# First-layer context: both halves of v in one product, added by row halves, and a new order of the first loads

**Profiler page.** The page is one execution under the profiler, slowest core; times in us unless marked ns, Lnnn a source line. Parts: engine busy times, 40 slices in busy tenths (PEclk is TensorE's granted clock), DMA queues, the critical chain, the costliest instruction groups (busy, mean ns, idle before and its releaser), DMA issues.

```text
span 1109.4 us, 21330 instructions
## 1 busy us (share of the span) xinstructions
PE 1047.2 (94%) x7339; PEld 958.0 (86%) x7339; DVE 840.2 (76%) x1696; ACT 675.8 (61%) x1899; POOL 518.8 (47%) x634
## 2 busy tenths in 40 slices
PE   7678999899899799999999999999999999999997
PEld 6568789789778688888899999999999999899997
DVE  6587787887767668887777777778777777777776
ACT  3676666766665445555666666666666666555554
POOL 5474775675685000007844444443444443588200
PEclk9899999999999999999999999999999999999999
DMA  6836756756764286624544564445545543333130
GB/s 210 233 109 203 184 164 204 205 166 205 188 206 149 91 253 179 220 82 157 173 139 140 157 193 152 148 135 159 161 140 177 154 157 99 109 102 93 65 115 19
DMA packets 140778, 171.85 MB, mean 155 GB/s; under 512 B 11264, under 2 KB 103808, under 8 KB 139776
## 3 DMA queue, kind: packets, MB, share of 16 engines
q1 hardware_dynamic: 137312, 161.96, 48.4%
q0 software_dynamic: 3072, 8.39, 2.4%
q10 hardware_dynamic: 288, 0.13, 0.0%
HBM read 122.01 MB, written 48.43 MB: 154 GB/s over the span
## 4 chain that ended last, share of the span: by engine, by line
PE 62%; DVE 15%; POOL 7%; DMA 6%; ACT 5%; issue 3%; SPq 2%; DVEq 0%; POOLq 0%; ACTq 0%
PE ps_m L1712 26%; PE ps_s L1712 9%; PE ps_t L1712 7%; PE ps_b L1712 4%; DMA d_w_head<-parts 3%; POOL d_xs L1341 3%; PE ps_t L1867 2%; PE ps_c L1867 2%; PE ps_c L1712 2%; ACT probs L510 2%; DVE neg_max L800 2%; PE ps_b L858 2%; DMA d_q_scr<-sT 2%; DVE pT L804 1%; PE ps_m L858 1%
## 5 line engine op out<-in xcount | busy, mean ns | idle before, releaser
L1712 PE MATMUL ps_m<-xTa,w_qk 128*128 128x512 f32 x768 | 199.0, 398 | 4.2 <-DVE v L1528 1.6
L1459 ACT ACTIVATE probs_a<-ps_s,neg_max_a 128x256 f32<-128x256 f32 x256 | 117.8, 472 | 139.6 <-DVE neg_max_a L1676 139.6
L1712 PEld LDWEIGHTS ps_m<-xTa,w_qk 128*128 128x128 f32 x768 | 136.8, 188 | 34.7 <-issue 5.4
L510 ACT ACTIVATE probs<-ps_s,neg_max 128x128 f32<-128x128 f32 (+1 forms) x256 | 104.7, 420 | 59.4 <-DVE neg_max L800 58.1
L1676 DVE TENSOR_REDUCE neg_max_a<-ps_s 128x2 f32<-128x512 f32 x128 | 87.8, 690 | 43.3 <-PE ps_s L1712 41.7
L1358 POOL CAST we_down<-raw_down_e 128x256 fp32r<-128x256 f32 x47 | 18.7, 397 | 207.8 <-DMA raw_down_e<-in_we_down 207.8
L1712 PE MATMUL ps_m<-w_v,xTa 128*128 128x256 f32 x768 | 106.1, 288 | 0.0
L1712 PE MATMUL ps_s<-kTa,qTa 128*128 128x256 f32 x768 | 102.9, 283 | 0.3 <-DVE kTa L1498 0.2
L1712 PE MATMUL ps_t<-pTa,v 128*128 128x256 f32 x762 | 102.8, 284 | 0.0
L1712 PEld LDWEIGHTS ps_s<-kTa,qTa 128*128 128x128 f32 x768 | 96.7, 192 | 1.0 <-DVE kTa L1498 0.7
L1712 PEld LDWEIGHTS ps_t<-pTa,v 128*128 128x128 f32 x762 | 96.2, 191 | 0.1
(11 more groups left out here) (261 smaller groups left out, 2793.9 us busy)
## 6 DMA issues: line engine op xcount, KB each, us to landing
w_qk<-d_w_head SPq DMA_DIRECT2D x64, 512.0 KB, 3.9
raw_up<-in_we_up SPq DMA_DIRECT2D x47, 352.0 KB, 3.6
d_w_head<-parts SPq DMA_DIRECT2D x128, 128.0 KB, 2.8
raw_down_e<-in_we_down SPq DMA_DIRECT2D x47, 256.0 KB, 2.9
codes<-in_w_codes SPq DMA_DIRECT2D x64, 128.0 KB
q<-d_q_scr SPq DMA_DIRECT2D x28, 256.0 KB, 5.6
scales<-in_w_scales SPq DMA_DIRECT2D x48, 128.0 KB
d_xs<-zeros SPq DMA_DIRECT2D x16, 384.0 KB, 6.0
```

Source lines behind the costliest of these rows:

```text
L510: last = act.activation(probs[:, g % 3, a * w:(a + 1) * w], ps_s[g % 2][:, a * w:(a + 1) * w], ACT.Exp, bias=neg_max[:, g % 2, a:a + 1], s ...
L1459: last = act.activation(probs[:, s, t, :], ps_s[s][:, t * SEQ:(t + 1) * SEQ], ACT.Exp, bias=neg_max[:, s, t:t + 1], scale=1.0, accum_out=s ...
L1712: last = pe.matmul(out, lhs[i], rhs[j], start=start and n == 0, stop=stop and n == 2, skip_group_check=True)
```

**Starting point.**

- median of 3 runs: 1109.38 us (1107.54 to 1109.59)
- the profiled execution: 1111.17 us, span 1109.4 us, mean granted clock 0.995
- busy share of the span: TensorE 94%, VectorE 76%, ScalarE 61%, GpSimd 47%
- first layer, 60 to 340 us: busy: TensorE 254.9 us, VectorE 220.5, ScalarE 183.6, GpSimd 184.9 of 280
- start, 20 to 35 us: busy: TensorE 8.1 us, VectorE 6.6, ScalarE 3.1, GpSimd 8.6 of 15; granted clock 0.83
- longest single wait of TensorE: 6.2 us at L914, for the reload of q
- waits of TensorE for VectorE's pT (L804): 20.5 us in 28 waits

**Task.**

```python
x = L0_attn_x                                   # [8, 256, 256]
xn = layernorm(x)
qkv = xn @ Wqkv_w.T + Wqkv_b                    # q: 256, k: 16, v: 16
scores = einsum('bqhd,bkd->bhqk', q, k) / 4     # causal mask
attn = softmax(scores)
ctx = einsum('bhqk,bkd->bqhd', attn, v)         # [b, q, 16, 16]
x = x + ctx.reshape(8, 256, 256) @ out_w.T + out_b + ffn0(xn)
x = x + attention1(layernorm(x)) + experts1(layernorm(x))
```

**Patch.** A block's product of v's high part with the high probabilities and that of v's low part with them become one: the strip holds v twice and its low half between, 64 columns apart, so that one window of 128 columns has a head's v in one half of the rows and its low half in the other. Heads 0 to 3 and 4 to 7 of a group write to the left and to the right half of the PSUM bank. ScalarE copies the row halves with the low parts, crossing them over, and VectorE adds the row halves with the high parts; the next block's context waits for these additions (c_taken). At the start the stores of q go sequence by sequence, the first reload comes before the first weight store, the second reload and the next x move into the loop, the prepared scales go out on the load queue ahead of the gate weights, and the late weights are converted from step 9 (LATE_AT 8) instead of step 6.

```diff
--- before.py
+++ after.py
@@ -56,6 +56,9 @@
 
     QW = D + P + HD0
     V_AT = P - HD0
+    HALF = P // 2
+    LEFT = HALF - HD0
+    BOTH = TP * 3 * HALF + LEFT
     def sb(name, shape, dt=F32):
         return nc.alloc_sbuf_tensor(name, shape, dt)
 
@@ -110,7 +113,10 @@
     assert nc.sbuf_base <= region_heads + 4 * HEADS0 * PAIR
     nc.sbuf_base = region_heads + 4 * HEADS0 * PAIR
     x_in = sb("x_in", [P, 2, TP, D])
-    v_wide = sb("v_wide", [P, 2 * TP * P + V_AT], R32)
+    v_all = sb("v_all", [P, BOTH + TP * P + V_AT], R32)
+    v_both, v_high = v_all[:, 0:BOTH], v_all[:, BOTH:]
+    v_slots = v_both[:, 0:TP * 3 * HALF].rearrange("p (t a n) -> p t a n", a=3, n=HALF)[:, :, :, LEFT:]
+    v_alone = v_high[:, 0:TP * P].rearrange("p (t n) -> p t n", n=P)[:, :, V_AT:]
     region_stage = nc.sbuf_base
     hT = [sb(f"hT{i}", [P, len(HT), PAIR], R32) for i in range(2)]
     region_probs = nc.sbuf_base
@@ -260,7 +266,7 @@
     late_parts = [(raw_o[:], [w[:] for w in w_o]), (raw_s2[:], [w[:] for w in w_s2]),
                   (raw_gw[:], [w_gate1[:, :, i * EXPERTS:(i + 1) * EXPERTS] for i in range(2)]),
                   *[(raw_s13[:, c, :], [w[:, c, :] for w in w_s13]) for c in range(DC)]]
-    OUT_WEIGHTS, LATE_AT, LATE_LOADS = 1, 5, 6
+    OUT_WEIGHTS, LATE_AT, LATE_LOADS = 1, 8, 6
 
     own = sem("dve_own")
     x_half, x_got = sem("x_half"), sem("x_got")
@@ -273,6 +279,7 @@
     var_ok = sem("var_ok")
     zero_ok = sem("zero_ok")
     q3_rest = sem("q3_rest")
+    c_taken = sem("c_taken")
     cleared = sem("cleared")
     rstd_ok = sem("rstd_ok")
     ln_done = sem("ln_done")
@@ -336,13 +343,16 @@
         def load_x(p):
             sp.dma_start(x_in[:, p % 2, :, :], dram["x"].rearrange("(u t p) n -> u p t n", t=TP, p=P)[p]).then_inc(x_got, 16)
 
+        def store_rows(s, c):
+            sp.dma_start(dram["q_scr"][s, c].rearrange("i p t -> p i t"),
+                         q_both[:, :, c, s * SEQ:(s + 1) * SEQ].bitcast(F32)).then_inc(q_out[s], 16)
+
         def store_q(p, c):
             sp.wait_ge(item_done.sem, item_done.at(0, number["q", p, c] + 1))
             if p:
                 sp.wait_ge(q3_got[1], 64 * p)
             for s in range(2):
-                sp.dma_start(dram["q_scr"][s, c].rearrange("i p t -> p i t"),
-                             q_both[:, :, c, s * SEQ:(s + 1) * SEQ].bitcast(F32)).then_inc(q_out[s], 16)
+                store_rows(s, c)
 
         def load_q(p, s):
             sp.wait_ge(q_out[s], 16 * DC * (p + 1))
@@ -377,6 +387,9 @@
                 .then_inc(landed, 16)
         for dst, name, landed in ((raw_qkv, "w_qkv", qkv_in), (small, "small", qkv_in), (raw_gate, "w_gate", gate_up_in),
                                   (raw_up, "w_up", gate_up_in)):
+            if name == "w_gate":
+                sp.wait_ge(scaled, 1)
+                sp.dma_start(every_scale(dram["q_scales"]), q_scales[:]).then_inc(scales_out, 16)
             sp.dma_start(dst[:], dram[name]).then_inc(landed, 16)
         sp.dma_start(ob[:], dram["out_b"].partition_broadcast(P)).then_inc(ob_in, 16)
         sp.wait_ge(scales_out, 16)
@@ -384,17 +397,18 @@
             load_chunk(n)
         for i in range(2):
             sp.sem_inc(w_out[i].sem, 32)
-        for c in range(DC):
-            store_q(0, c)
+        for s in range(2):
+            for c in range(DC):
+                sp.wait_ge(item_done.sem, item_done.at(0, number["q", 0, c] + 1))
+                store_rows(s, c)
+        load_q(0, 0)
         chunk(0)
-        load_q(0, 0)
-        load_q(0, 1)
-        chunk(1)
         late_loads = [(raw_down, "w_down"), (raw_o, "w_o"), (raw_s2, "w_s2"), (raw_gw, "w_gw"), (raw_s13, "w_s13")]
         for dst, name in late_loads:
             sp.dma_start(dst[:], dram[name]).then_inc(late_in, 16)
+            if name == "w_o":
+                chunk(1)
         sp.dma_start(s_down[:], dram["s_down"].rearrange("(a n) -> a n", a=1).partition_broadcast(P)).then_inc(late_in, 16)
-        load_x(1)
         sp.wait_ge(zero_ok, 1)
         for g in range(ALL):
             p, n = divmod(g, NU)
@@ -404,10 +418,11 @@
                 load_q(p + 1, 0)
             if chunk_of(p, n) is not None and p * CHUNKS + chunk_of(p, n) >= 2:
                 chunk(p * CHUNKS + chunk_of(p, n))
-            if n == 2 and p:
+            if n == (2 if p else 0):
                 load_q(p, 1)
-            if n == 5 and 0 < p < TURNS - 1:
-                sp.wait_ge(x1_ok.sem, x1_ok.at(0, TP * p))
+            if n == (5 if p else 3) and p < TURNS - 1:
+                if p:
+                    sp.wait_ge(x1_ok.sem, x1_ok.at(0, TP * p))
                 load_x(p + 1)
             if n == 8 and p:
                 store_normed(p - 1)
@@ -423,6 +438,9 @@
             sp.wait_ge(w_out[i].sem, w_out[i].at(TURNS * CHUNKS // 2, 0))
         return store_normed, store_logits, store_sum
 
+    def every_scale(t):
+        return t.rearrange("a b (c n) -> (a b c) n", n=P)
+
     def gpsimd(pool):
         pool.memset(zeros[:], 0.0).then_inc(zero_ok, 1)
         pool.memset(ident[:], 0.0).then_inc(filled, 1)
@@ -433,7 +451,7 @@
                            pattern=[[-1, P]], channel_multiplier=1).then_inc(const_ok, 1)
         pool.affine_select(out=mask_f[:], in_=mask_f[:], compare_op=ALU.is_ge, fill=MASKED, base=0,
                            pattern=[[-1, P]], channel_multiplier=1).then_inc(const_ok, 1)
-        for padded in (k3[:], v_wide[:]):
+        for padded in (k3[:], v_all[:]):
             pool.memset(padded.bitcast(F32), 0.0).then_inc(pads_zero, 1)
         pool.memset(w_gate1[:].bitcast(F32), 0.0).then_inc(pads_zero, 1)
         roots = [0]
@@ -563,12 +581,9 @@
             if kind == "ffn":
                 ffn_parts(item)
 
-        every_scale = lambda t: t.rearrange("a b (c n) -> (a b c) n", n=P)
         act.dma_start(q_scales[:], every_scale(dram["w_scales"][0])).then_inc(scales_in, 16)
         act.wait_ge(scales_in, 16)
         act.activation(q_scales[:], q_scales[:], ACT.Copy, scale=HD1 ** -0.5).then_inc(scaled, 1)
-        act.wait_ge(scaled, 1)
-        act.dma_start(every_scale(dram["q_scales"]), q_scales[:]).then_inc(scales_out, 16)
         act.wait_ge(qkv_in, 32)
         for raw, (high, _), scale in qkv_parts:
             act.activation(high, raw, ACT.Copy, scale=scale).then_inc(qkv_high, 1)
@@ -603,7 +618,8 @@
                 act.wait_ge(pv_ok.sem, pv_ok.at(0, p * NU + group_end[i] + 1))
                 if p or i:
                     act.wait_ge(item_done.sem, item_done.at(0, number[ctx_before(p, i)] + 1))
-                act.activation(ctx_raw[:], ps_c[:, 0:D], ACT.Copy).then_inc(item_act.sem, 1)
+                act.activation(ctx_raw[HALF:P, :], ps_c[0:HALF, D:2 * D], ACT.Copy)
+                act.activation(ctx_raw[0:HALF, :], ps_c[HALF:P, 0:D], ACT.Copy).then_inc(item_act.sem, 1)
             for item in late[g]:
                 kind, p, i = item
                 if kind == "norm":
@@ -726,10 +742,10 @@
             by_part = out[:, SEQ:SEQ + 4 * HD0].rearrange("p (t i d) -> p i t d", t=2, i=2)
             link(dve.tensor_tensor(vf[:, s], by_part[:, 0], bv, ALU.add))
             link(dve.tensor_tensor(vf[:, s], vf[:, s], by_part[:, 1], ALU.add))
-            v_high, v_low = (v_wide[:, i * TP * P:(i + 1) * TP * P].rearrange("p (t n) -> p t n", n=P)[:, 2 * s:2 * s + 2, V_AT:]
-                             for i in range(2))
-            link(dve.tensor_copy(v_high, vf[:, s]))
-            dve.tensor_tensor(v_low, vf[:, s], v_high.bitcast(F32), ALU.subtract).then_inc(item_done.sem, 1)
+            own = slice(2 * s, 2 * s + 2)
+            link(dve.tensor_copy(v_alone[:, own], vf[:, s]))
+            dve.tensor_tensor(v_slots[:, own, 1], vf[:, s], v_alone[:, own].bitcast(F32), ALU.subtract)
+            dve.tensor_copy(v_slots[:, own, 0:3:2], vf[:, s].unsqueeze(2).to_broadcast([P, 2, 2, HD0])).then_inc(item_done.sem, 1)
 
         def early_item(item):
             kind, p, i = item
@@ -744,10 +760,13 @@
 
         def context(item):
             _, p, i = item
-            dve.wait_ge(item_full.sem, item_full.at(0, number[item] + 1))
             dve.wait_ge(item_act.sem, item_act.at(0, act_number[item] + 1))
             if p or i:
                 dve.wait_ge(ctx_low.sem, ctx_low.at(0, TP * p + i))
+            for rows, at in ((slice(0, HALF), 0), (slice(HALF, P), D)):
+                dve.tensor_tensor(ctx_raw[rows, :], ctx_raw[rows, :], ps_c[rows, at:at + D], ALU.add).then_inc(c_taken, 1)
+            dve.wait_ge(c_taken, 2 * (TP * p + i + 1))
+            dve.wait_ge(item_full.sem, item_full.at(0, number[item] + 1))
             dve.tensor_tensor(ctx_f[:], bank(item)[:, 0:D], ctx_raw[:], ALU.mult).then_inc(item_done.sem, 1)
 
         def residual(item):
@@ -929,17 +948,17 @@
             p, s, t, j, nj = units[g]
             pe.wait_ge(t_low.sem, t_low.at(0, g + 1))
             if j == 0 and (p or s or t):
```

(14 more changed lines are left out.)

**Effect.** New time over old: 1.0145, so slower.

| | before | after |
|---|---|---|
| median | 1109.49 us | 1125.55 us |
| ratio | 1 | 1.0145 (95% interval 1.0124 to 1.0165) |
| span of the profiled execution | 1109.4 us | 1125.9 us |
| last drain of ps_c in the first layer begins | 371.7 us | 385.0 us |
| TensorE busy | 1047.2 us | 1040.5 us |

The account below looks back on a forecast made before the run. The prediction held that no engine alone bounds the first layer, TensorE coming nearest. It summed 11 - 7 + 4 = 8 us less, giving 1101 us with a range of 1091 to 1109.

Parts of the forecast that it names:

- Half of the 22.5 us that TensorE saves would reach the end, 11 us: First layer: one of three products leaves each of 192 context blocks, TensorE issues 22.5 us less, 11 us reach the end.
- A third of the 21 us added to VectorE and ScalarE would count, 7 us: First-layer contexts: second ScalarE copy, two VectorE additions and wider copy of v add 21 us; 7 us should count.
- Cutting the rows in halves: Drain of 16 contexts: a half-row ScalarE copy priced at 0.38 us like 128 rows, each VectorE addition about 0.42 us.
- The next context's wait for the additions: First layer: the next context now waits for VectorE's additions; named beside the 21 us of added work, without its own size.
- The start would give 4 us: Kernel start: needed half of q stored first, no weight store ahead of its reload, other half's reload later: 4 us off.
- The strongest way to the other side: First layer and start: VectorE carries the steps, additions count fully, TensorE's saving is lost: 1116 us; any slower outcome 0.10.
- 2 us for a later start: Kernel start, within the slower case: gate weights that now load behind the scales cost 2 us.

**Why the prediction was wrong.**

The measured change is 16 us slower, where 8 us faster was forecast. The main cause is the additional work of VectorE at the drain of each context: two additions of 0.42 us for each of 16 blocks, 13.3 us of records. With these additions and TensorE's wait for them taken out of the changed kernel, the loss fell from 16.1 to 4.4 us; with two VectorE operations of the same size and that wait put into the kernel before, it took 9.3 us more. A shorter wait of TensorE for VectorE, put in without any work, moved the time by no measurable amount.

- **Half of the 22.5 us that TensorE saves would reach the end, 11 us.** This step failed. With the third product left out and nothing else changed the kernel took 1110.12 us, 0.13% more than before and not less. The products had stood, at least in part, in time in which TensorE would have waited for VectorE anyhow: its wait for pT, the transposed probabilities that VectorE splits, rose from 20.5 to 28.3 us. That TensorE was busy for 91% of the time between 60 and 340 us told how long its records were, not that the steps waited for it.
- **A third of the 21 us added to VectorE and ScalarE would count, 7 us.** The mechanism was right and the size was not. The whole drain put alone into the kernel before, its copies, additions and wait, cost 1.23%, 13.6 us. That is about 70% of the added records (13.4 us of VectorE and 6.1 us of ScalarE) instead of a third. In every step the row maximum, the exponentials, the transposes and the split of the probabilities follow each other across engines, and two of these are VectorE's. In one drain of the changed kernel the next maximum, 0.60 us, stands behind the two copies, the two additions, the product and two more operations of VectorE. With VectorE's added operations and their wait alone, ScalarE waited 69.3 us for the row maxima in the first 480 us instead of 58.1 us. VectorE is busy for 79% and still its place in the order sets the steps.
- **Cutting the rows in halves.** The prediction priced an addition of 64 rows like the operation on 128 rows, and this was right: 0.419 against 0.416 us on VectorE, 0.38 against 0.38 us on ScalarE. The Trainium skill, in "VectorE: DVE Perf Modes" under "Why `tensor_reduce` can't reduce along partition axis", describes the 128 lanes as independent pipelines that stream along the free dimension. The trace agrees on VectorE: half the rows, the same time.
- **The next context's wait for the additions.** It was listed as a cost and it shows as 8.9 us in the changed kernel, yet it isn't the main cause. With a wait for VectorE's product alone put into the kernel before, 3.0 us of waiting appeared and the time stayed (ratio 1.0013, interval 0.9998 to 1.0027). With the new drain put in, but its two VectorE operations made to read SBUF alone so that TensorE need not wait for them, the time did not fall: 1125.54 us, where the drain with the wait took 1121.82 us. These operations took 19.5 us there instead of 13.4 us, so the price of the wait itself stays open. TensorE then waited 31.3 us for pT, where with the drain as it is it waited 19.6 us for pT and 8.1 us for these operations: the wait had only moved.
- **The start would give 4 us.** This failed too. The new order of loads alone took 1109.31 us against 1108.78 us. The first scores did start 3.5 us sooner in the changed kernel, but GpSimd then waited 12.35 us for a weight store and TensorE 4.9 us for GpSimd, and TensorE's granted clock, which had fallen shortly before that wait, was 0.53 around it. The gain was given back at the first output projection, 45 us after it was made.
- **The strongest way to the other side** was that VectorE carries the steps, so that the additions count in full and TensorE's saving is lost in waiting. In the main this is what happened, though the additions with their wait counted for 9.3 to 11.6 us of their 13.3. The forecast gave any slower outcome a chance of 0.10 and this one a time of 1116 us. Its own terms, 13 us of additions and 2 us for a later start, come to about 1124 us, near the 1125.55 us measured; that they come so near is luck in part, since no later start showed.

Each put alone into the kernel before, two products instead of three cost 1.4 us, the drain 13.6 us and the new order of loads 0.1 us, 15 of the 16 us together.

TensorE's granted clock was lower in the changed kernel than before, 0.96 instead of 0.99 between 60 and 340 us and 0.94 instead of 1.00 between 340 and 420 us, and single stretches grew with it: the twelve products after the wait of 4.9 us took 2.76 us instead of 1.60 us. It isn't the main cause, since the new drain alone lost 13.6 us with 1.00 and 0.98 in these stretches. How much of the last 2 to 3 us it holds was not measured. With the additions taken out of the changed kernel, the executions with a mean granted clock of 0.994 took 1110.10 and 1111.52 us and those with 0.985 took 1115.85 and 1118.00 us. Clock and time go together there; which of them brings about the other was not tested.

**What to carry to other kernels.**

Ask which engine's operations the next step's first link stands behind, and price added work on that engine at most of its length, however busy the other engines look: here 9.3 to 11.6 us of 13.3 counted. A product removed from TensorE is worth something only if a run without it is faster; leaving it out in one test answers that before the drain for it is built. And an earlier start counts only as far as the slowest queue that the work meets next, here the weight stores behind the late loads.

**What the runs showed of the hardware.**

Two VectorE operations on 64 rows and 256 columns were added to each of 16 contexts. With one operand from PSUM they took 0.42 us each (32 of 32, at most 0.43 us); with the new drain alone, 20 of these 32 ran beside a GpSimd instruction. With both operands from SBUF, one of them a tile of zeros, 15 of 32 took 0.55 to 0.95 us. All of these 15 ran beside GpSimd's products and differences of weights; the 12 that had no GpSimd instruction beside them took 0.42 us. The other 5 took 0.40 to 0.42 us beside GpSimd: three of them had begun 0.1 us before the GpSimd product that they mostly ran beside, and two ran beside a GpSimd operation on one column. The timelines of VectorE and GpSimd show one slow pair:

```profile
51.81 1.43 DVE L753 TENSOR_TENSOR ctx_raw<-ctx_raw,zeros 64x256 f32<-64x256 f32 x2 [1.29 <-ACT ctx_raw L608]
```

```profile
51.34 0.74 POOL L454 TENSOR_TENSOR codes<-codes,scales 128x256 f32<-128x256 f32 x1
52.16 0.80 POOL L456 TENSOR_TENSOR parts<-codes,parts 128x256 fp32r<-128x256 f32 x1
```

Two operations that take 0.87 us alone took 1.43 us here. The Trainium skill, in "SBUF — State Buffer" under "Who interferes with whom", states that a VectorE instruction with two SBUF inputs contends with a GpSimd instruction that reads SBUF, and that one with at most one SBUF input, outside the 2-port perf modes, doesn't. These runs agree for 15 of the 20 operations that ran beside GpSimd with two SBUF inputs, which were slowed, and for all 20 with one, which were not.
